# q split into half-precision parts in SBUF and turned by a DMA transpose

## The chip, the cores and the metric

One core of a Trainium2 chip runs the kernel: one program over the engines PE (matrix products), DVE (vector), ACT (activations), POOL (general) and SP, which here only issues DMAs. The metric is the time of one execution on the device in microseconds, as the median of several runs.

## The reference, cut to what matters

A cross attention and a selected feed-forward layer, both added to x. x is two sequences of 256 rows of 512, the context two of 512 rows of 512. There are 32 query heads of 128, and each of the 8 KV heads serves 4 of them.

```python
q = (layernorm(x) @ q_proj_w.T)            # 32 heads of 128
k, v = ctx @ k_proj_w.T, ctx @ v_proj_w.T  # 8 heads of 128
q = q_norm_w * q * rsqrt(mean(q*q) + eps)  # per head
k = k_norm_w * k * rsqrt(mean(k*k) + eps)
attn = softmax(q @ k.T / sqrt(128) + mask)
x = x + (attn @ v) @ o_proj_w.T
x = x + ffn(layernorm(x))                  # 512 x 512, rows and columns selected by cluster
```

Only the product of the two norm weights reaches the scores, as each score is a sum over the 128 places of a head. So it can be multiplied into q or into k.

## The kernel before, in words

Every float32 product is made of half-precision ones. A tile is split into a high part, its value rounded to fp16, and a low part, what the rounding left; three matmuls (high by high, high by low, low by high) give one product. The high part is written by ACT or POOL and the low part by DVE (`low_part`, L749: value times scale, minus high part) or POOL.

The first stage, up to about 108 us, projects K and V. It walks over 8 tiles of 128 context rows. Each K tile is normed by its rows, turned on PE (`k_turn`, L331, a transpose by the identity matrix) into a PSUM bank, and split from there: `k_part` (L562, ACT) writes the high part with the constant scale `K_SCALE`, `k_low` (L786, DVE) the low part. Beside that x is normed and turned, and the first three q tiles are made (`first_q_proj`, `first_q_turn`, `first_q_part`, `first_q_low`).

The second stage is the attention. It goes over 8 groups g (one KV head with its 4 query heads) and in each over 4 tiles tt of 128 queries, 32 *units* u = 4g + tt in all. In each unit the four heads h follow one another, and each engine has its own program with the same order of units and heads:

- PE (`group`, L443): `scores` of head h (3 matmuls, L407), and behind them a part of another unit's work: at h = 0 the second half of the product with V of unit u-2 (`pv`, L423) and the q turn (L469); at h = 1 the projection of the q tile v = u+3 (`q_proj`, L388, 12 matmuls); at h = 2 the output projection of unit u-2 (`o_proj`, L429, 12 matmuls); at h = 3 the first half of the product of unit u-1. With the turn left out these are 48 matmuls of 512 columns.
- DVE (`group`, L937): the masked maximum of each head's scores (`mask_max`, L918), the low part of the head before (`p_low`, L923), a scaled sum and its reciprocal (`inverse`, L908 and L911); at h = 1 the low part of the attention output (`attn_low`, L928) and that of q (`q_low`, L903); at h = 2 the sum of squares of the new q tile (`q_sum`); at h = 3 the residual sum (`add_out`) and the norm of the new q tile (`q_norm`, L895).
- ACT (`group`, L672): the exponential of each head (L662); at h = 1 the high part of the attention output (`attn_part`, L669) and, behind the exponential, that of q (`q_part`, L658); at h = 2 the squares of q; and the scaling and high part of weight pieces.
- POOL (`group`, L1179): the high part of each head's probabilities (`p_high`, L1170), which waits for the reciprocal; behind it at h = 0 and h = 2 the low part of a weight piece (`w_low`, L1115); at h = 2, ahead of that, the inverse root of the q sums (`inv_rms`, L1127 and L1130).
- SP (`group`, L275): for each head a DMA transpose of its split probabilities (`turn_probs`, L254, 128 x 1024 fp16), and loads of weight pieces, one whole group ahead.

A q tile passes like this: projected into the bank QP in unit u for v = u+3, squared, summed, normed into `normed` (float32, two sides). In unit u+1 PE turns it into the bank QTB, ACT and DVE split it there into `qT` with the scale `qk_w[:, 3:4]`, the product of the norm weights for each place of a head, one value per partition after the turn. Its scores come in unit u+3. The turn waits for the norm and for the split of the tile before it, which reads the same bank:

```python
if h == 0 and turns_q:
    pe.wait_ge(q_normed, v)
    pe.wait_ge(q_lo, v - 1)
    turn(QTB, normed[:, tt % 2]).then_inc(qT_done, 1)
```

The banks and buffers are fixed by hand: four banks for scores, QP, QTB, PV and OP; the order on each engine is the order of the program, and semaphores tie the engines together.

Of the kernel before, what the change touches and what calls it, by code (L numbers as in the profile page):

```python
# [14 lines left out]
ALU = mybir.AluOpType  # L15
# [42 lines left out]
def build(nc, x_d, ctx_d, mask_d, wq_d, wk_d, wv_d, wo_d, qw_d, kw_d, bias_d, cen_d, asg_d, out_d):  # L58
# [28 lines left out]
    with ExitStack() as ctx:  # L87
# [18 lines left out]
        qT = sb("qT", [P, 2, TT, N], F16)  # L106
# [48 lines left out]
        dense = stage[:, WK1].rearrange("p (t n) -> p t n", t=TT)  # L155

# [5 lines left out]
        QP, QTB, PV, OP = bank("q_proj"), bank("q_turn"), bank("pv"), bank("o_proj")  # L162
        V_BANK = (PV, OP)
# [34 lines left out]
        q_normed, q_hi, q_lo = sem("q_normed"), sem("q_hi"), sem("q_lo")  # L198

# [16 lines left out]

        block = ctx.enter_context(nc.Block())
# [3 lines left out]
        def _(sp):  # L221
# [10 lines left out]
            load_weights(stage[:, WK0], wk_d[0], wk_loaded[0])  # L232
            load_weights(stage[:, WV0], wv_d[0], wv_loaded[0])
# [9 lines left out]
            sp.dma_start(qk_w[:, 0:1], qw_d).then_inc(norm_w_loaded, 16)  # L243
            sp.dma_start(qk_w[:, 1:2], kw_d).then_inc(norm_w_loaded, 16)
# [29 lines left out]

            def group(g, first_group=False, last_group=False, last_load=False):  # L275
                for tt in range(TT):
                    u = TT * g + tt
                    for h in range(R):
# [20 lines left out]
        def _(pe):  # L299
# [88 lines left out]
            def q_proj(v, tt, q, parity):  # L388
                pe.wait_ge(q_normed, v)
                for c in range(C):  # L390
                    if tt == 0:
                        pe.wait_ge(wq_lo, C * q + c + 1)
                    for n, (a, b) in enumerate(PASSES):
                        last = nc.tensor.matmul(QP[:], xT[:, a, c, tt * P:(tt + 1) * P], w_parts[:, q_slot[parity], b, c],  # L394
                                                start=(c == 0 and n == 0), stop=(c == C - 1 and n == 2))
                last.then_inc(q_proj_done, 1)

            def scores(i, g, tt, h):
# [7 lines left out]
                for n, (a, s) in enumerate(PASSES):  # L406
                    last = nc.tensor.matmul(S[h][:], qT[:, a, tt, h * P:(h + 1) * P],  # L407
# [35 lines left out]
            def group(g, parity, first_group=False, last_group=False):  # L443

                for tt in range(TT):
# [3 lines left out]
                    turns_q = past(u, 1) and (not last_group or tt <= 1)  # L449
# [101 lines left out]
        def _(act):  # L551
# [38 lines left out]
            k_square(0, 1)  # L590
            k_part(0, 0)
# [26 lines left out]
            act.wait_ge(qk_w_ready, 1)  # L618
# [5 lines left out]
            def first_q_part(v):  # L624
                act.wait_ge(qT_done, v + 1)
                nc.scalar.activation(qT[:, HI, ds(v, 1)].rearrange("p o n -> p (o n)"), QTB[:], ACT.Copy,
                                     scale=qk_w[:, 3:4]).then_inc(q_hi, 1)
# [26 lines left out]
            def q_part(v, tt, bank):  # L654
                act.wait_ge(qT_done, v + 1)
                if past(v, TT):
                    act.wait_ge(scores_done, R * (v - TT) + R)
                nc.scalar.activation(qT[:, HI, tt], bank[:], ACT.Copy, scale=qk_w[:, 3:4]).then_inc(q_hi, 1)  # L658
# [13 lines left out]
            def group(g, parity, first_group=False, last_group=False):  # L672
                for tt in range(TT):
# [4 lines left out]
                    for h in range(R):  # L678
# [10 lines left out]
                        if h == 2 and has_v:  # L689
                            q_square(v, QP, (tt + 1) % 2)  # L690
# [9 lines left out]
                        if h == 1 and turns_q:  # L700
                            q_part(v - 1, (tt + 2) % TT, QTB)
# [46 lines left out]
        def _(dve):  # L748
# [500 lines left out]
```

## Time and profile before

| | us |
|---|---|
| median of 3 runs | 498.73 (497.96 to 499.0) |
| profiled execution, its own time | 497.14 |
| its span, first to last instruction | 495.3 |
| PE busy | 462.9 (93%) |
| DVE busy | 408.4 (82%) |
| ACT busy | 263.7 (53%) |
| POOL busy | 247.1 (50%) |
| mean granted clock of PE | 0.989 |

A busy time is the union of an engine's instructions over the span, so it says how full an engine is on average and not which wait ends last in a stage. The chain of work that ended last is made up of PE rows for 77% and of DVE rows for 13%. In a timeline a row gives the start in us from the span's beginning, the duration, the engine, the line, the operation and the tiles; in square brackets stands how long the engine was idle ahead of it and what released it.

### The profile page before, as it was taken

To read this page: it belongs to the slowest core of one execution; us is meant where nothing else is said; L and a number is where in the kernel's file an instruction comes from. 1 tells how busy PE (TensorE), PEld (TensorE's weight loads), DVE (VectorE), ACT (ScalarE), POOL (GpSimd) and SP (SyncE) were. 2 spreads that over 40 slices of the span, in tenths; PEclk is the share of its full clock that TensorE was granted. 3 is DMA by queue.
4 is the path that set the end of the run, shared out by engine and by line. 5 is a ranking of instruction groups with operands and counts; after the bars stand their busy time and mean duration, and the time that the engine had idled before them with its cause. 6 is when DMAs were issued, how large, how long until landed. Compare 5 with 4: busy or idle time off the path is not lost.

```text
span 495.3 us, 8860 instructions
## 1 busy us (share of the span) xinstructions
PE 462.9 (93%) x2245; PEld 218.6 (44%) x2245; DVE 408.4 (82%) x970; ACT 263.7 (53%) x562; POOL 247.1 (50%) x326
## 2 busy tenths in 40 slices
PE   3899999988889999999999999999999999976994
PEld 1355554543444444444444444444444444433442
DVE  5976665456889999999999989999998998997587
ACT  1344453265556666666666666566666656653211
POOL 6733332235565655566555556656555665643110
PEclk9999999998999999999999999999999999999999
DMA  8861001003867787677777676677766765655402
GB/s 270 323 211 45 0 30 54 0 3 81 174 128 150 142 148 148 147 149 143 149 150 144 141 147 154 132 149 151 145 141 144 157 130 106 99 95 98 73 0 87
DMA packets 149895, 61.11 MB, mean 123 GB/s; under 512 B 137008, under 2 KB 137136, under 8 KB 149744
## 3 DMA queue, kind: packets, MB, share of 16 engines
q1 hardware_dynamic: 149872, 60.84, 56.4%
q8 instruction: 10, 0.16, 0.1%
q14 instruction: 13, 0.11, 0.1%
HBM read 26.22 MB, written 1.05 MB: 55 GB/s over the span
## 4 chain that ended last, share of the span: by engine, by line
PE 77%; DVE 13%; issue 5%; POOL 2%; DMA 1%; ACT 1%; POOLq 0%; SPq 0%; DVEq 0%; ACTq 0%
PE o_proj L439 15%; PE q_proj L394 14%; PE scores L407 14%; PE pv L423 12%; PE scores L305 7%; PE o_proj L305 4%; PE pv L305 4%; PE q_turn L311 3%; DVE w_parts L751 3%; DVE stage L923 3%; DVE ring L918 2%; PE q_proj L305 2%; PE scores L311 1%; POOL rms L1130 1%; DMA stage<-in_wk 1%
## 5 line engine op out<-in xcount | busy, mean ns | idle before, releaser
L1170 POOL TENSOR_SCALAR stage<-ring,inv_total 128x512 f16<-128x512 f32 x128 | 88.5, 692 | 151.3 <-DVE inv_total L911 151.3
L662 ACT ACTIVATE ring<-ring,neg_max 128x512 f32<-128x512 f32 x128 | 92.4, 722 | 134.2 <-DVE neg_max L918 133.7
L923 DVE SCALAR_TENSOR_TENSOR stage<-ring,inv_total,stage 128x512 f16<-128x512 f32 x128 | 113.0, 883 | 7.7 <-POOL stage L1170 7.3
L918 DVE CUSTOM_DVE_ANT_0 ring<-scores,mask 128x512 f32<-128x512 f32 x128 | 88.0, 687 | 26.1 <-PE scores L407 23.5
L407 PE MATMUL scores<-kT,qT 128*128 (+1 forms) x384 | 103.8, 381 | 2.1 <-DVE normed L771 2.1
L439 PE MATMUL o_proj<-w_parts,attnT 128*128 128x512 f16 x384 | 90.2, 386 | 4.4 <-DVE attnT L751 4.4
L423 PE MATMUL pv<-ctx_mem,vals 128*128 128x512 f16 x384 | 93.0, 379 | 0.0
L1115 POOL TENSOR_TENSOR w_parts<-stage,w_parts 128x512 f16<-128x512 f32 (+1 forms) x68 | 81.4, 1198 | 0.6 <-issue 0.5
L394 PE MATMUL q_proj<-w_parts,xT 128*128 128x512 f16 x348 | 81.2, 384 | 0.0
L439 PEld LDWEIGHTS o_proj<-w_parts,attnT 128*128 128x128 f16 x384 | 37.9, 99 | 52.1 <-DVE attnT L751 5.9
L423 PEld LDWEIGHTS pv<-ctx_mem,vals 128*128 (+1 forms) x384 | 37.6, 98 | 45.1
L407 PEld LDWEIGHTS scores<-kT,qT 128*128 128x128 f16 x384 | 37.7, 98 | 40.7 <-DVE normed L771 2.4
L305 PE MATMUL scores<-w_parts,ctx_mem 128*128 128x512 f16 x192 | 46.8, 395 | 8.3 <-DVE w_parts L751 8.3
L394 PEld LDWEIGHTS q_proj<-w_parts,xT 128*128 128x128 f16 x348 | 34.5, 99 | 41.9 <-issue 1.8
L1130 POOL TENSOR_TENSOR rms<-ss_eps,neg_half 128x4 f32<-128x4 f32 x48 | 49.3, 1027 | 4.0
L767 DVE TENSOR_REDUCE ss<-squares 128x4 f32<-128x512 f32 x45 | 30.7, 682 | 17.4 <-ACT squares L560 17.4
L576 ACT ACTIVATE stage<-stage 128x512 f32<-128x512 f32 (+1 forms) x68 | 41.6, 617 | 0.0
L581 ACT CAST w_parts<-stage 128x512 f16<-128x512 f32 (+1 forms) x68 | 40.9, 604 | 0.0
L1127 POOL TENSOR_SCALAR ss_eps<-ss 128x4 f32<-128x4 f32 x48 | 9.6, 199 | 57.5 <-DVE ss L767 50.2
L305 PEld LDWEIGHTS scores<-w_parts,ctx_mem 128*128 (+1 forms) x192 | 19.0, 100 | 32.4 <-issue 9.7
L311 PE MATMUL q_turn<-ident,normed 128*128 128x128 f32 x132 | 20.9, 281 | 9.3 <-DVE normed L771 4.9
L560 ACT ACTIVATE squares<-scores 128x512 f32<-128x512 f32 x16 | 9.6, 597 | 32.8 <-PE scores L305 32.8
(93 smaller groups left out, 500.4 us busy)
## 6 DMA issues: line engine op xcount, KB each, us to landing
stage<-in_wq SPq DMA_DIRECT2D x36, 256.0 KB, 3.6
stage<-in_wo SPq DMA_DIRECT2D x32, 256.0 KB, 3.7
stage<-in_wk SPq DMA_DIRECT2D x8, 256.0 KB, 5.6
ctx_mem<-stage SPq DMA_TRANSPOSE x128, 3.1
stage<-in_wv SPq DMA_DIRECT2D x4, 256.0 KB, 6.0
ring<-in_wv SPq DMA_DIRECT2D x4, 256.0 KB, 7.4
acc<-in_x SPq DMA_DIRECT2D x1, 1024.0 KB, 10.7
stage<-in_ctx SPq DMA_DIRECT2D x1, 1024.0 KB, 4.8
```

The costliest lines, as they stand in the source:

```text
L305: last = nc.tensor.matmul(out, lhs(a, c), w[:, b, c], start=(c == 0 and n == 0), stop=(c == C - 1 and n == 2))
L394: last = nc.tensor.matmul(QP[:], xT[:, a, c, tt * P:(tt + 1) * P], w_parts[:, q_slot[parity], b, c], start=(c == 0 and n == 0), stop=(c == ...
L407: last = nc.tensor.matmul(S[h][:], qT[:, a, tt, h * P:(h + 1) * P], kT[:, s, b * TB:(b + 1) * TB, ds(g, 1), :].rearrange("p t o k -> p t ( ...
L423: last = nc.tensor.matmul(PV[:], vals[:, a, b * TB + k, ds(g, 1), :].rearrange("p o d -> p (o d)"), pT[:, tt % 2, s, k], start=(k == 0 and ...
L439: last = nc.tensor.matmul(OP[:], attnT[:, a, h * P:(h + 1) * P], w_parts[:, o_slot[parity], s, h], start=(h == 0 and n == 0), stop=(h == R ...
L576: nc.scalar.activation(at, at, ACT.Copy, scale=W_SCALE).then_inc(scaled_sem, 1)
L662: nc.scalar.activation(ring[:, h], ring[:, h], ACT.Exp, bias=neg_max[:, h:h + 1], scale=-1.0, accum_out=total[:, h:h + 1]).then_inc(exp_re ...
L918: nc.vector.tensor_tensor_reduce(ring[:, h], S[h][:], mask[:, tt % QB], 1.0 / S_SCALE, BIG, ALU.add, ALU.min, neg_max[:, h:h + 1]).then_in ...
L923: nc.vector.scalar_tensor_tensor(probs[:, h, LO], ring[:, h], inv_total[:, h:h + 1], probs[:, h, HI], ALU.mult, ALU.subtract).then_inc(p_l ...
L1115: nc.gpsimd.tensor_tensor(at(LO), stage[:, src, ds(k * N, N)], at(HI), ALU.subtract).then_inc(lo_sem, 1)
L1130: nc.gpsimd.tensor_tensor(rms[:, side], ss_eps[:, side], neg_half[:], ALU.pow).then_inc(rms_sem, 1)
L1170: nc.gpsimd.tensor_scalar(probs[:, h, HI], ring[:, h], inv_total[:, h:h + 1], 1.0, ALU.mult, ALU.mult).then_inc(p_hi, 1)
```

## The change

Three edits go together.

First, the steady q tiles are split before they are turned. ACT writes the high part and DVE the low part of `normed` (float32, in SBUF) into `q_parts` (fp16, in a block of the stage memory that is free by then), with a constant scale. Then SP issues one DMA transpose that turns both parts, 128 x 1024 fp16, into `qT`, whose layout changes for it. PE's turn in each unit goes, and PE waits for the landing instead of the low part. ACT's split moves from h = 1 to h = 0. The first three tiles keep their turn on PE.

Second, the product of the norm weights is applied to K: `k_part` and `k_low` take `qk_w[:, 3:4]` as scale. The two weight vectors are loaded, and their product made, at the beginning of the kernel.

Third, with QTB free, `q_proj` alternates between QP and QTB, and waits for the norm of the tile before the last one.

```diff
-        qT = sb("qT", [P, 2, TT, N], F16)
+        qT = sb("qT", [P, TT, 2, N], F16)
+        qT_runs = qT[:].rearrange("p t s (h q) -> p t (s h) q", h=R)
...
+        q_parts = stage[:, WK1, 0:2 * N].bitcast(F16).rearrange("p (b s n) -> p b s n", b=2, s=2)
...
+        Q_BANK = (QP, QTB)
...
             load_weights(stage[:, WK0], wk_d[0], wk_loaded[0])
+            sp.dma_start(qk_w[:, 0:1], qw_d).then_inc(norm_w_loaded, 16)
+            sp.dma_start(qk_w[:, 1:2], kw_d).then_inc(norm_w_loaded, 16)
             load_weights(stage[:, WV0], wv_d[0], wv_loaded[0])
...
+            def turn_q(v, tt, side):
+
+                split = held(sp, v + 1)
+                sp.wait_ge(ctx1_loaded, 16)
+                sp.wait_ge(q_lo, split)
+                sp.dma_start_transpose(qT_runs[:, tt], q_parts[:, side].rearrange("p s n -> p (s n)")
+                                       ).then_inc(q_landed[tt], 16)
...
                         turn_probs(R * u + h, u, tt, h)
+                        if h == 0 and turns_q:
+                            turn_q(u + 2, (tt + 2) % TT, tt % 2)
...
             def q_proj(v, tt, q, parity):
-                pe.wait_ge(q_normed, v)
+                pe.wait_ge(q_normed, 3 if isinstance(v, int) and v == 3 else v - 1)
+                if isinstance(v, int) and v == 4:
+                    pe.wait_ge(q_lo, 3)
...
-                        last = nc.tensor.matmul(QP[:], xT[:, a, c, tt * P:(tt + 1) * P], w_parts[:, q_slot[parity], b, c],
+                        last = nc.tensor.matmul(Q_BANK[(tt + 1) % 2][:], xT[:, a, c, tt * P:(tt + 1) * P], w_parts[:, q_slot[parity], b, c],
...
-                    pe.wait_ge(q_lo, u + 1)
+                    if first_group and tt < 3:
+                        pe.wait_ge(q_lo, u + 1)
+                    else:
+                        pe.wait_ge(q_landed[tt], q_landings(g, tt))
...
-                        if h == 0 and turns_q:
-                            pe.wait_ge(q_normed, v)
-                            pe.wait_ge(q_lo, v - 1)
-                            turn(QTB, normed[:, tt % 2]).then_inc(qT_done, 1)
...
-                                     TR[half][:], ACT.Copy, scale=K_SCALE).then_inc(k_hi, 1)
+                                     TR[half][:], ACT.Copy, scale=qk_w[:, 3:4]).then_inc(k_hi, 1)
...
-                nc.scalar.activation(qT[:, HI, tt], bank[:], ACT.Copy, scale=qk_w[:, 3:4]).then_inc(q_hi, 1)
+            def q_high(v, g, tt, side):
+
+                act.wait_ge(q_normed, v + 1)
+                if past(v, 5):
+                    act.wait_ge(q_landed[tt], q_landings(g, tt))
+                nc.scalar.activation(q_parts[:, side, HI], normed[:, side], ACT.Copy,
+                                     scale=Q_SCALE * HEAD ** 0.5).then_inc(q_hi, 1)
...
-                        if h == 1 and turns_q:
-                            q_part(v - 1, (tt + 2) % TT, QTB)
+                        if h == 0 and turns_q:
+                            q_high(v - 1, g, tt, tt % 2)
...
-                low_part(at(LO), TR[half][:], K_SCALE, at(HI)).then_inc(k_lo, 1)
+                low_part(at(LO), TR[half][:], qk_w[:, 3:4], at(HI)).then_inc(k_lo, 1)
...
+            dve.wait_ge(norm_w_loaded, 32)
+            nc.vector.tensor_tensor(qk_w[:, 2:3], qk_w[:, 0:1], qk_w[:, 1:2], ALU.mult).then_inc(qk_w_step, 1)
+            dve.wait_ge(qk_w_step, 1)
+            nc.vector.tensor_scalar(qk_w[:, 3:4], qk_w[:, 2:3], -K_SCALE, None, ALU.mult).then_inc(qk_w_ready, 1)
+            dve.wait_ge(qk_w_ready, 1)
             k_sum(0, 0)
...
-                low_part(qT[:, LO, tt], bank[:], qk_w[:, 3:4], qT[:, HI, tt]).then_inc(q_lo, 1)
+                low_part(q_parts[:, side, LO], normed[:, side], Q_SCALE * HEAD ** 0.5,
+                         q_parts[:, side, HI]).then_inc(q_lo, 1)
```

## Rows read from the trace of the kernel before

**Rows 1.** Busy times of one stretch: us, each engine's busy us (instructions), clock, DMA share, GB/s

```profile
238.00:284.00 46.00, 46.00 (x222) 21.58 (x221) 42.12 (x106) 29.61 (x65) 26.80 (x34) 1.00 0.69 144
```

**Rows 2.** Timeline of PE, around one unit

```profile
267.67 0.62 PE L311 MATMUL q_turn<-ident,normed 128*128 128x128 f32 x4
268.12 0.81 PE L407 MATMUL scores<-kT,qT 128*128 x3
...
278.49 0.62 PE L311 MATMUL q_turn<-ident,normed 128*128 128x128 f32 x4
```

**Rows 3.** Timeline of DVE, over the same unit

```profile
268.43 0.75 DVE L923 SCALAR_TENSOR_TENSOR stage<-ring,inv_total,stage 128x512 f16<-128x512 f32 x1 [0.24 <-POOL stage L1170]
...
270.15 0.69 DVE L751 SCALAR_TENSOR_TENSOR attnT<-pv,attnT 128x512 f16<-128x512 f32 x1
270.75 1.24 DVE L923 SCALAR_TENSOR_TENSOR stage<-ring,inv_total,stage 128x512 f16<-128x512 f32 x1
...
272.17 0.73 DVE L751 SCALAR_TENSOR_TENSOR qT<-q_turn,qk_w,qT 128x512 f16<-128x512 f32 x1
...
274.02 0.74 DVE L923 SCALAR_TENSOR_TENSOR stage<-ring,inv_total,stage 128x512 f16<-128x512 f32 x1
...
274.87 0.17 DVE L911 RECIPROCAL inv_total<-total 128x1 f32<-128x1 f32 x1
275.56 0.69 DVE L918 CUSTOM_DVE_ANT_0 ring<-scores,mask 128x512 f32<-128x512 f32 x1 [0.53 <-PE scores L407]
...
279.24 0.75 DVE L923 SCALAR_TENSOR_TENSOR stage<-ring,inv_total,stage 128x512 f16<-128x512 f32 x1 [0.24 <-POOL stage L1170]
```

**Rows 4.** Timeline of POOL, over the same unit

```profile
270.29 1.16 POOL L1115 TENSOR_TENSOR w_parts<-stage,w_parts 128x512 f16<-128x512 f32 x1
272.45 0.69 POOL L1170 TENSOR_SCALAR stage<-ring,inv_total 128x512 f16<-128x512 f32 x1 [1.01 <-DVE inv_total L911]
275.22 0.69 POOL L1170 TENSOR_SCALAR stage<-ring,inv_total 128x512 f16<-128x512 f32 x1 [2.08 <-DVE inv_total L911]
...
277.25 1.28 POOL L1115 TENSOR_TENSOR w_parts<-stage,w_parts 128x512 f16<-128x512 f32 x1
```

**Rows 5.** Timeline of DVE and POOL, in the first unit of a later group

```profile
203.49 0.75 DVE L923 SCALAR_TENSOR_TENSOR stage<-ring,inv_total,stage 128x512 f16<-128x512 f32 x1
...
210.10 0.16 DVE L911 RECIPROCAL inv_total<-total 128x1 f32<-128x1 f32 x1
...
212.49 1.16 POOL L1115 TENSOR_TENSOR w_parts<-stage,w_parts 128x512 f16<-128x512 f32 x1
...
214.35 0.75 DVE L923 SCALAR_TENSOR_TENSOR stage<-ring,inv_total,stage 128x512 f16<-128x512 f32 x1 [0.30 <-POOL stage L1170]
```

**Rows 6.** Instructions by line: line, engine, operation, tiles, count, busy us, mean ns, idle

```profile
L751 DVE SCALAR_TENSOR_TENSOR ctx_mem<-stage,ctx_mem 128x512 f16<-128x512 f32 (+1 forms) x8 | 5.5, 682 | 5.2 <-ACT ctx_mem L553 5.2
```

**Rows 7.** Timeline of ACT, over the unit of rows 2 to 4

```profile
269.45 0.59 ACT L669 ACTIVATE attnT<-pv 128x512 f16<-128x512 f32 x1
```

**Rows 8.** The transposes of line L260: ns min/median/max, starts; landing

```profile
L260 SPq DMA_TRANSPOSE ctx_mem<-stage x128: 1231/1233/2163, 115.6 to 467.8; - x128
...
DMA to landing us min/median/max: 3.0/3.1/4.8
```

**Rows 9.** Timeline of SP and DVE: the norm weights' load and product

```profile
29.18 0.43 SPq L244 DMA_DIRECT2D qk_w<-in_k_norm  x1
...
72.83 0.15 DVE L854 TENSOR_TENSOR qk_w<-qk_w 128x1 f32<-128x1 f32 x1
73.02 0.15 DVE L856 TENSOR_SCALAR qk_w<-qk_w 128x1 f32<-128x1 f32 x1
```

**Rows 10.** Timeline of PE and DVE, in the first units of the attention

```profile
124.36 0.66 PE L311 MATMUL q_turn<-ident,normed 128*128 128x128 f32 x4 [2.70 <-DVE normed L771]
...
131.63 0.69 DVE L918 CUSTOM_DVE_ANT_0 ring<-scores,mask 128x512 f32<-128x512 f32 x1 [0.92 <-PE scores L407]
...
138.42 0.75 DVE L923 SCALAR_TENSOR_TENSOR stage<-ring,inv_total,stage 128x512 f16<-128x512 f32 x1 [0.50 <-POOL stage L1170]
```

More of the change, by code:

```diff
@@ L198, in build @@
         q_normed, q_hi, q_lo = sem("q_normed"), sem("q_hi"), sem("q_lo")
+        q_landed = [sem(f"q_landed{tt}") for tt in range(TT)]
         scores_done, max_ready, exp_ready = sem("scores_done"), sem("max_ready"), sem("exp_ready")
@@ L215, in landings, with q_landings @@
             return 16 * (2 * g + tt // 2 + 1)
+        def q_landings(g, tt):
+            return 16 * (g + 1 if tt == 3 else g)
         block = ctx.enter_context(nc.Block())
@@ L277, in group @@
                     u = TT * g + tt
+                    turns_q = past(u, 1) and (not last_group or tt <= 1)
                     for h in range(R):
@@ L406, in scores @@
                 for n, (a, s) in enumerate(PASSES):
-                    last = nc.tensor.matmul(S[h][:], qT[:, a, tt, h * P:(h + 1) * P],
+                    last = nc.tensor.matmul(S[h][:], qT[:, tt, a, h * P:(h + 1) * P],
                                             kT[:, s, b * TB:(b + 1) * TB, ds(g, 1), :].rearrange("p t o k -> p t (o k)"),
@@ L448, in group @@
                     has_v = not last_group or tt == 0
-                    turns_q = past(u, 1) and (not last_group or tt <= 1)
                     prev = (g, tt - 1) if tt >= 1 else (g - 1, TT - 1)
                     prev2 = (g, tt - 2) if tt >= 2 else (g - 1, tt + 2)
-                    pe.wait_ge(q_lo, u + 1)
+                    if first_group and tt < 3:
+                        pe.wait_ge(q_lo, u + 1)
+                    else:
+                        pe.wait_ge(q_landed[tt], q_landings(g, tt))
                     for h in range(R):
@@ L590, in _ @@
             k_square(0, 1)
+            act.wait_ge(qk_w_ready, 1)
             k_part(0, 0)
@@ L625, in first_q_part @@
                 act.wait_ge(qT_done, v + 1)
-                nc.scalar.activation(qT[:, HI, ds(v, 1)].rearrange("p o n -> p (o n)"), QTB[:], ACT.Copy,
-                                     scale=qk_w[:, 3:4]).then_inc(q_hi, 1)
+                nc.scalar.activation(qT[:, ds(v, 1), HI].rearrange("p o n -> p (o n)"), QTB[:], ACT.Copy,
+                                     scale=Q_SCALE * HEAD ** 0.5).then_inc(q_hi, 1)
             with act.Fori(LN_TILES, T - 1) as t:
@@ L652, in q_square @@
                 nc.scalar.activation(squares[:, side], bank[:], ACT.Square).then_inc(q_sq, 1)
[L654 to L657, printed above, removed]
-                nc.scalar.activation(qT[:, HI, tt], bank[:], ACT.Copy, scale=qk_w[:, 3:4]).then_inc(q_hi, 1)
+            def q_high(v, g, tt, side):
[3 more added lines that the diff above has]
+                nc.scalar.activation(q_parts[:, side, HI], normed[:, side], ACT.Copy,
+                                     scale=Q_SCALE * HEAD ** 0.5).then_inc(q_hi, 1)
             def exponentials(i, h):
@@ L896, in q_norm, with q_low @@
                 dve.wait_ge(q_rms, v + 1)
-                if past(v, 2):
-                    dve.wait_ge(qT_done, v - 1)
                 scale_rows(side, bank, normed[:, side]).then_inc(q_normed, 1)
-            def q_low(v, tt, bank):
+            def q_low(v, side):
                 dve.wait_ge(q_hi, v + 1)
-                low_part(qT[:, LO, tt], bank[:], qk_w[:, 3:4], qT[:, HI, tt]).then_inc(q_lo, 1)
+                low_part(q_parts[:, side, LO], normed[:, side], Q_SCALE * HEAD ** 0.5,
+                         q_parts[:, side, HI]).then_inc(q_lo, 1)
             def inverse(i, h):
@@ L965, in group @@
                         if h == 3 and has_v:
-                            q_norm(v, (tt + 1) % 2, QP)
+                            q_norm(v, (tt + 1) % 2, Q_BANK[tt % 2])
                         if h == 1 and turns_q:
-                            q_low(v - 1, (tt + 2) % TT, QTB)
+                            q_low(v - 1, tt % 2)
                         if last_group:
```

14 lines of the change are left out of this document (3 added, 11 removed).

## The prediction, made before the change was run

> **What bounds the kernel now.** I read the stretches first. In the attention part PE is busy for 46.00 of 46.00 us at granted clock 1.00, DVE for 42.12, POOL for 26.80, ACT for 29.61 [rows 1]. So PE looks like the bound, and its timeline gives the period of one unit (one tile of 128 queries for one KV head): the q turn starts at 267.67 and again at 278.49, 10.82 us later, with no idle time between [rows 2]. The turn itself holds PE for 268.12 - 267.67 = 0.45 us; the other 48 matmuls need 10.82 - 0.45 = 10.37 us.
>
> If that were all, a unit would fall to 10.37 us. But the second reading, DVE beside POOL, shows a loop that is almost as long and does not go through PE. Follow one unit from the low part of the fourth head, at 268.43 [rows 3]. DVE then works without an idle row to the reciprocal of head 2, at 274.87 for 0.17, so until 275.04: 6.61 us. That reciprocal releases POOL's high part of head 2 at 275.22 [rows 4], behind which POOL has the root of the q sums, the weight low part (277.25, 1.28 us) and the high part of head 3. DVE's next low part of head 3 waits for that one and starts at 279.24 [rows 3]: 4.20 us after 275.04. The loop is 6.61 + 4.20 = 10.81 us, PE's own period.
>
> That is no accident. DVE does wait for PE in it: 0.53 us before the maximum of head 3, at 275.56 [rows 3]. The wait pushes the low part of head 2 back until it lies over the start of POOL's weight low part, which then takes 1.28 us. In a unit where the two don't overlap, it takes 1.16, and from the reciprocal's end (210.10 + 0.16) to the low part at 214.35 there are 4.09 us [rows 5]. So 0.53 us of waiting for PE costs the loop 4.20 - 4.09 = 0.11 us, and only that much comes back when PE is no longer late: 6.61 + 4.09 = 10.70. The first unit of each group has 0.16 us more on DVE (203.49 to 210.26 is 6.77) [rows 5], now absorbed in the slack towards PE; over four units 0.04. The loop without PE is 10.74 us.
>
> **The change part by part.** *PE loses the turn*: 0.45 us a unit off PE, which makes it 10.37. What is late next is the DVE-POOL loop; POOL's work in it is unchanged.
>
> *DVE's q low part* reads two SBUF tiles and an immediate in place of PSUM and a per-partition scale. Now it takes 0.73 us [rows 3]. The nearest row with two SBUF inputs and an immediate is the context low part, 682 ns [rows 6]. Gain 0.05 us a unit, if POOL does not disturb it. The bounds are 0.68 (nothing disturbs it) and 1.24, which the low part of head 0 takes at 270.75 because POOL's weight low part is running (270.29 to 271.45): it ends 0.54 us after that, and an undisturbed one takes 0.75 [rows 3, 4]. I take 0.68, because of the order: the q low part starts at 272.17, and POOL's high part of head 1 only at 272.45 [rows 3, 4], as that waits for the reciprocal just ahead of the q low part. POOL is the one that waits, some 0.3 us, and it ends near 273.5, ahead of the low part of head 1 at 274.02 [rows 3], which needs it.
> The Trainium skill (SBUF — State Buffer, "Who interferes with whom") says that a VectorE instruction with two SBUF inputs contends with a GpSimd instruction that reads SBUF, and that the one issued first blocks the other wholly; the rows agree so far (1.24 beside 0.75, 1.28 beside 1.16). By that rule this edit gives POOL and DVE a new place to collide in every unit: it is the slower rival below.
>
> *ACT's q high part* moves from behind the exponential of head 1 to behind that of head 0, so ahead of the cast of a weight piece and of the attention part. The latter took 0.59 us for the same shape, ended at 270.04 [rows 7], and DVE took it up at 270.15 [rows 3]. The move makes it 0.5 to 0.6 us later. The cast it also delays would end near 270.1, ahead of POOL's weight low part at 270.29 [rows 4]. The cover for DVE: its next instruction, the low part of head 0, would start at 270.75 but is held by POOL until about 271.25 (it ends at 271.99, an undisturbed one takes 0.75). 0.50 us are free, so the cost is 0 to 0.1; and in the new loop DVE reaches the maximum of head 0 earlier against POOL, and with it ACT starts earlier. I take 0. If POOL did not hold the low part, this edit would cost up to 0.6.
>
> *The DMA transpose.* SP has one more to issue a unit: 1.23 us [rows 8], behind a wait for the q low part. What stands behind it on SP is one weight load, for a slot needed a group later, and the transpose of head 1, whose low part comes some 2 us after the q low part; so at most some 0.5 us late, for a product half a unit off. It lands in 3.1 (at most 4.8) us [rows 8], and its scores run almost two units later. The DMA share is 0.69 now [rows 1]; if all of that were the four transposes, a fifth would make it 0.86. Cost 0. The cover is the distance from the last low part of a unit, 268.43, to its product, which PE starts behind the scores of head 3 that DVE takes up at 275.56 [rows 3]: 7 us against 0.75 + 1.2 + 3.1; if it were gone, PE would wait for what is over.
>
> *Two banks for q*, and PE's wait on q_normed one tile older: nothing waits there now; 0. *Norm weights on K*: high and low parts of K with a per-partition scale, about 0.05 us longer each (0.73 against 0.68 [rows 3, 6]), 16 times each, under a PE that is full in that stage; 0. *The weights' product* moves to DVE's start, ahead of the first sum of squares: two instructions of 0.15 us, 0.19 apart [rows 9], 0.4 us on DVE's chain there; where they stood, nothing is gained. Their loads stand ahead of the first V weights on SP, 0.43 us each [rows 9]: 0 to 0.9, I take 0, as the four K pieces ahead still have to land and be split.
>
> *First units.* Here the turn makes PE wait 2.70 us for DVE's norm at 124.36, and PE's projection behind it comes so late that DVE waits 0.92 us at 131.63 [rows 10]. With the turn gone PE is about 3 us earlier, and that wait goes: -1.0 with the shorter q low part. The other wait of that sort lies in the steady part.
>
> **The sum.** From 138.42 [rows 10] on there are 27 units of 10.82 us before the last group drops its projections. New: 10.74 - 0.05 = 10.69; 27 x 0.13 = 3.5. 3.5 + 1.0 - 0.4 = 4.1 us. The profiled execution took 497.14 us (span 495.3, and 1.8 around it), the median is 498.73, 1.6 higher; I take the difference off the median: 494.6.
>
> **Rivals.**
> 1. *PE sets the pace after all*: 10.37 a unit, 27 x 0.45 = 12.2, with the start 12.8: 485.9. For it: PE's full rows. Against: the loop through POOL holds no PE row.
> 2. *The loop keeps its length*: DVE's part grows by what the waits give back (attention part late by 0.1, q low part at 0.75 or more): 10.82, and the start's 0.6: 498.1, and down to 497.7 or up to 499.7 with the start's bounds.
> 3. *Slower: the q low part loses to POOL.* If POOL's high part of head 1 gets in first, DVE's q low part is held for it: 0.69 long, of which the last 0.20 does not hold (271.45 against 271.25), so 0.49 on DVE's stretch that nothing covers: 10.69 + 0.49 = 11.18, 27 x 0.36 = 9.7 slower, less 0.6: 507.8. A hold of half that gives 501.2. It decides from the point where the q low part starts more than 0.28 us later against the reciprocal than now (272.17 to 272.45); the wait for ACT's high part could do that, but that one is now done long before.
> 4. *The transpose or the clock*: landings past the 7 us, or a lower clock since PE would idle 0.3 us a unit, where it now never stops at clock 1.00 [rows 1]. A landing at the longest time seen, 4.8, still leaves about 0.3 us. If it decides, 0.2 to 0.4 us a unit (27 units: 5.4 to 10.8) on top of the forecast: 500 to 505.4.
>
> **How the numbers follow.** Forecast 0.60 (492.5 to 497), rival 1 0.06, rival 2 0.15, rival 3 0.13, rival 4 0.06. About 0.2%, 1 us, is what a measurement of this kernel can tell. Faster: 0.60 + 0.06 and a small part of rival 2: 0.68; same 0.13; slower 0.19. Both signs have weight, so the range goes from 489.5 (beyond the forecast's own range towards rival 1) to 500.0 (rival 2 whole and the mildest of 3 and 4); what is left out is the rest of rivals 1, 3 and 4, under 0.2.
>
> **What would show it.** In the changed profile: units of 10.65 to 10.7 us; PE with some 0.3 us idle a unit, ahead of the o projection, for DVE's attention low part; no DVE wait before the maximum of head 3, but one of about 0.6 before the low part of head 3, for POOL; the q low part at 0.68 and POOL's high part of head 1 at about 1.0. Wrong if the q low part is near 1.2, if PE is still without idle time, or if the loop has a new row between its 6.6 us on DVE and the 4.1 us behind POOL.

## The result, and the profile after

The changed kernel takes 492.38 us (median of 4 runs, 490.95 to 493.68); the kernel before, in the same runs, 498.35 (495.84 to 499.0). The ratio is 0.9885, with a 95% interval of 0.985 to 0.992: faster by a little over 1%, 6.0 us between the medians. The forecast was 494.6, with a range of 489.5 to 500.0. The profiled execution of after took 491.9 us (span 490.0, mean granted clock 0.983); that of before 497.14 (495.3, 0.989). The readings below explain these 5.3 us of span.

The stretch of [rows 1] after the change, with the same columns:

```profile
238.00:284.00 46.00, 45.47 (x209) 19.95 (x208) 42.14 (x110) 28.59 (x64) 27.45 (x35) 1.00 0.87 171
```

PE is no longer full: 45.47 of 46.00. The DMA share went from 0.69 to 0.87, where the bound in the prediction was 0.86, and the clock stayed at 1.00. PE's timeline, answering [rows 2]:

```profile
264.91 2.75 PE L415 MATMUL q_proj<-w_parts,xT 128*128 128x512 f16 x12
267.50 0.81 PE L428 MATMUL scores<-kT,qT 128*128 x3
268.41 2.76 PE L460 MATMUL o_proj<-w_parts,attnT 128*128 128x512 f16 x12
...
275.55 2.75 PE L415 MATMUL q_turn<-w_parts,xT 128*128 128x512 f16 x12
```

The turn is gone; L415 writes the two banks by turns (q_proj, q_turn). From one projection to the next are 275.55 - 264.91 = 10.64 us. The o projection starts 0.91 us after the scores ahead of it, where the projection follows the scores of 264.27 after 0.64: some 0.27 us idle in each unit. DVE over the unit, answering [rows 3]:

```profile
265.77 0.75 DVE L943 SCALAR_TENSOR_TENSOR stage<-ring,inv_total,stage 128x512 f16<-128x512 f32 x1 [0.50 <-POOL stage L1190]
...
267.67 0.69 DVE L772 SCALAR_TENSOR_TENSOR attnT<-pv,attnT 128x512 f16<-128x512 f32 x1
268.27 1.06 DVE L943 SCALAR_TENSOR_TENSOR stage<-ring,inv_total,stage 128x512 f16<-128x512 f32 x1
...
269.51 0.67 DVE L772 SCALAR_TENSOR_TENSOR stage<-normed,stage 128x512 f16<-128x512 f32 x1
...
272.15 0.16 DVE L931 RECIPROCAL inv_total<-total 128x1 f32<-128x1 f32 x1
272.40 0.69 DVE L938 CUSTOM_DVE_ANT_0 ring<-scores,mask 128x512 f32<-128x512 f32 x1
...
273.62 0.74 DVE L943 SCALAR_TENSOR_TENSOR stage<-ring,inv_total,stage 128x512 f16<-128x512 f32 x1
...
276.40 0.75 DVE L943 SCALAR_TENSOR_TENSOR stage<-ring,inv_total,stage 128x512 f16<-128x512 f32 x1 [0.50 <-POOL stage L1190]
```

The four L943 rows are the low parts of heads 3, 0, 2 and again 3. The maximum of head 3 at 272.40 has no bracket: the wait of 0.53 us for PE is gone. The only wait left is the one for POOL, 0.50 us, ahead of the low part of head 3. The loop reads as in the prediction: 265.77 to the reciprocal's end at 272.31 is 6.54 us, from there to 276.40 is 4.09, together 10.63. The 24 units of the loop take 10.64 on the mean (first group's end, 159.33, to 414.76), against 10.82 before. POOL, answering [rows 4]:

```profile
269.79 0.95 POOL L1190 TENSOR_SCALAR stage<-ring,inv_total 128x512 f16<-128x512 f32 x1 [1.01 <-DVE inv_total L931]
272.50 0.69 POOL L1190 TENSOR_SCALAR stage<-ring,inv_total 128x512 f16<-128x512 f32 x1 [1.76 <-DVE inv_total L931]
273.28 0.19 POOL L1147 TENSOR_SCALAR ss_eps<-ss 128x4 f32<-128x4 f32 x1
273.56 1.01 POOL L1150 TENSOR_TENSOR rms<-ss_eps,neg_half 128x4 f32<-128x4 f32 x1
274.54 1.16 POOL L1135 TENSOR_TENSOR w_parts<-stage,w_parts 128x512 f16<-128x512 f32 x1
275.67 0.69 POOL L1190 TENSOR_SCALAR stage<-ring,inv_total 128x512 f16<-128x512 f32 x1
```

The high part of head 1 (269.79) lies under DVE's q low part of 0.67 us (269.51) and takes 0.95 instead of 0.69: POOL is the one that waits, and nobody waits for it. The weight low part takes 1.16, not the 1.28 of [rows 4].

**Units outside the loop.** The program repeats units 4 to 27 in a loop. The first group (units 0 to 3) and the last one (28 to 31) are written out. Unit 28, on DVE and POOL:

```profile
422.48 0.74 DVE L943 SCALAR_TENSOR_TENSOR stage<-ring,inv_total,stage 128x512 f16<-128x512 f32 x1
424.13 0.69 DVE L792 TENSOR_TENSOR normed<-q_proj,rms 128x512 f32<-128x512 f32 x1 [0.64 <-POOL rms L1150]
...
422.55 1.54 POOL L1150 TENSOR_TENSOR rms<-ss_eps,neg_half 128x4 f32<-128x4 f32 x1
```

Here the low part of head 2 starts 0.07 us before POOL's root; in the loop it starts 0.06 us after it (273.62 and 273.56). The root takes 1.54 instead of 1.01, DVE waits 0.64 us for it ahead of the norm, and the unit takes 11.17 us, where before's takes 10.81. What differs is on DVE: from the start of the reciprocal of head 2 to that of the maximum of head 3 are 0.25 us in the loop (272.15 to 272.40) and 0.12 in unit 28 (421.14 to 421.26), while POOL's high part of head 2 follows that reciprocal after 0.35 and 0.36. Why DVE goes on earlier there is not shown.

**Where the 5.3 us come from**, by the starts of the low part of head 3 and the rows in between:

| stretch | before | after | difference |
|---|---|---|---|
| to PE's row at 105.01 and 105.26 | 105.01 | 105.26 | +0.25 |
| from there to the scores behind the q projection at 113.0 | 11.95 | 10.33 | -1.62 |
| from there to the low part of head 3, unit 1 | 21.46 | 20.42 | -1.04 |
| units 2 and 3 | 21.74 | 23.32 | +1.58 |
| 24 units of the loop | 259.71 | 255.43 | -4.28 |
| unit 28 | 10.81 | 11.17 | +0.36 |
| the rest, to the span's end | 64.6 | 64.1 | -0.5 |

The second line is not the change's. In it the same 12 matmuls of the q projection take 4.11 us in before and 2.75 in after; over 113 to 125 us the granted clock reads 0.89 in before and 1.00 in after, and full pace is the 2.4 GHz level, half pace the 1.2 GHz level. In the 14 profiled executions of this study this row takes anything from 2.75 to 4.25, in kernels of both layouts: two copies that keep before's q path show 2.75 and 3.75, copies of after show 2.75, 3.37, 3.88 and 4.25. In unit 2 a stretch at half pace works against after:

```profile
138.66 4.35 PE L460 MATMUL o_proj<-w_parts,attnT 128*128 128x512 f16 x12 [2.32 <-DVE attnT L772]
```

After 2.32 us of idle time, 12 matmuls take 4.35 us in place of 2.76; 138 to 160 us has a clock of 0.92, where before has 1.00 there. DVE then waits for PE, and this changes the order in unit 2, where POOL's root is not held:

```profile
143.80 0.69 DVE L938 CUSTOM_DVE_ANT_0 ring<-scores,mask 128x512 f32<-128x512 f32 x1 [1.24 <-PE scores L428]
143.80 1.01 POOL L1150 TENSOR_TENSOR rms<-ss_eps,neg_half 128x4 f32<-128x4 f32 x1
```

### The profile page after: what moved, and what is told of

Its sections match the earlier page's. It is cut to its first block, busy times and chain, and to the rows that moved or that the text cites. A ratio compares the mean times of both kernels' runs of the same rounds, so it can differ in the third digit from the quotient of the medians.

```text
span 490.0 us, 8642 instructions
## 1 busy us (share of the span) xinstructions
PE 454.3 (93%) x2129; PEld 204.8 (42%) x2129; DVE 404.5 (83%) x970; ACT 261.5 (53%) x562; POOL 252.1 (51%) x326
## 4 chain that ended last, share of the span: by engine, by line
DVE 37%; PE 25%; issue 21%; ACT 10%; POOL 3%; DMA 1%; DVEq 1%; ACTq 1%; POOLq 0%; SPq 0%
DVE stage L943 15%; DVE ring L938 9%; PE scores L324 7%; PE o_proj L460 4%; PE o_proj L324 4%; PE pv L324 3%; ACT stage L678 3%; ACT w_parts L600 3%; ACT attnT L690 3%; DVE w_parts L772 2%; DVE inv_total L931 2%; PE q_proj L324 2%; PE scores L428 2%; DVE acc L954 1%; DVE total L928 1%
## 5 line engine op out<-in xcount | busy, mean ns | idle before, releaser
L1190 POOL TENSOR_SCALAR stage<-ring,inv_total 128x512 f16<-128x512 f32 x128 | 96.7, 755 | 139.5 <-DVE inv_total L931 139.5
L943 DVE SCALAR_TENSOR_TENSOR stage<-ring,inv_total,stage 128x512 f16<-128x512 f32 x128 | 106.8, 834 | 14.1 <-POOL stage L1190 14.1
L460 PE MATMUL o_proj<-w_parts,attnT 128*128 128x512 f16 x384 | 93.2, 395 | 10.4 <-DVE attnT L772 9.1
L1135 POOL TENSOR_TENSOR w_parts<-stage,w_parts 128x512 f16<-128x512 f32 (+1 forms) x68 | 78.7, 1157 | 1.0 <-issue 1.0
L460 PEld LDWEIGHTS o_proj<-w_parts,attnT 128*128 128x128 f16 x384 | 36.3, 101 | 66.6 <-DVE attnT L772 19.8
L1150 POOL TENSOR_TENSOR rms<-ss_eps,neg_half 128x4 f32<-128x4 f32 x48 | 50.4, 1049 | 4.0
L415 PE MATMUL q_proj<-w_parts,xT 128*128 128x512 f16 x180 | 41.3, 379 | 0.0
L415 PE MATMUL q_turn<-w_parts,xT 128*128 128x512 f16 x168 | 38.5, 379 | 0.0
L415 PEld LDWEIGHTS q_proj<-w_parts,xT 128*128 128x128 f16 x180 | 17.6, 98 | 21.0
```

The costliest lines, as they stand in the source:

```text
L415: last = nc.tensor.matmul(Q_BANK[(tt + 1) % 2][:], xT[:, a, c, tt * P:(tt + 1) * P], w_parts[:, q_slot[parity], b, c], start=(c == 0 and n ...
L460: last = nc.tensor.matmul(OP[:], attnT[:, a, h * P:(h + 1) * P], w_parts[:, o_slot[parity], s, h], start=(h == 0 and n == 0), stop=(h == R ...
L943: nc.vector.scalar_tensor_tensor(probs[:, h, LO], ring[:, h], inv_total[:, h:h + 1], probs[:, h, HI], ALU.mult, ALU.subtract).then_inc(p_l ...
L1135: nc.gpsimd.tensor_tensor(at(LO), stage[:, src, ds(k * N, N)], at(HI), ALU.subtract).then_inc(lo_sem, 1)
L1150: nc.gpsimd.tensor_tensor(rms[:, side], ss_eps[:, side], neg_half[:], ALU.pow).then_inc(rms_sem, 1)
L1190: nc.gpsimd.tensor_scalar(probs[:, h, HI], ring[:, h], inv_total[:, h:h + 1], 1.0, ALU.mult, ALU.mult).then_inc(p_hi, 1)
```

## The experiments

The theory: DVE and POOL bound a unit together. From DVE's low part of head 3 to the reciprocal of head 2 are 6.54 us, from there through POOL's chain back to the low part 4.09; PE needs 10.37 and has 0.27 us to spare. Rival A: PE still sets the pace, and the gaps in its timeline belong to a bound of its own. Rival B: DVE alone is the bound (42.1 of 46 us busy). Where no range is given, a time below is that of one execution; those of before taken beside them went from 495.3 to 499.9 us, so the argument goes by the length of a unit more than by the total.

**How much PE has to spare.** One and three extra matmuls of 512 columns in each unit (0.216 us each, from 12 in 267.50 - 264.91), into the bank that the q projection overwrites next:

```diff
                         pe.wait_ge(wq_lo, C * q + c + 1)
+                    for _ in range(1 if c == 0 else 0):      # 3 in the second kernel
+                        nc.tensor.matmul(Q_BANK[(tt + 1) % 2][:], xT[:, HI, c, tt * P:(tt + 1) * P],
+                                         w_parts[:, q_slot[parity], HI, c], start=True, stop=True)
```

> The changed kernel with one matmul of 512 columns more on PE in each unit, ahead of the q projection and overwritten by it: PE needs 10.37 + 0.22 = 10.59 us a unit. Theory (the loop of DVE and POOL sets the unit at 10.64, PE idles): still 10.64 a unit, 491 to 493.5 us. Rival (PE sets the pace and its idle time is only an effect of order): 10.86 a unit, 27 x 0.22 = 5.8 more, 498.

> The same with three such matmuls: PE needs 10.37 + 0.65 = 11.02 us a unit. Theory: PE is now the longer one, 11.02 a unit, 27 x 0.38 = 10.3 more, 502. Rival (PE's work adds up with the loop): 11.29 a unit, 27 x 0.65 = 17.5 more, 509.5. If PE had far more room than I think: no change, 492.

With one, 491.45 us and units of 10.647: nothing. With three, 500.63 us, and units of 11.01 once the lead of PE is used up (mean of the 24: 10.96). PE is full again, and before's wait is back:

```profile
238.00:284.00 46.00, 46.00 (x215) 20.86 (x214) 39.29 (x106) 29.20 (x65) 28.75 (x34) 1.00 0.85 171
```

```profile
266.60 0.69 DVE L941 CUSTOM_DVE_ANT_0 ring<-scores,mask 128x512 f32<-128x512 f32 x1 [0.77 <-PE scores L431]
```

The first fence is the stretch of [rows 1] in the kernel with three, the second its maximum of head 3 on DVE's timeline, which waits 0.77 us for PE. 0.22 us on PE are free and 0.65 cost 0.37, so PE's slack is between 0.22 and 0.28: rival A is out.

**Whether POOL is in the loop.** Half of the weight low part that POOL has between the root and the high part of head 3 is left out, once in after and once in before:

```diff
-                at = lambda s: w_parts[:, slot, s, ds(k, 1)].rearrange("p o n -> p (o n)")
-                nc.gpsimd.tensor_tensor(at(LO), stage[:, src, ds(k * N, N)], at(HI), ALU.subtract).then_inc(lo_sem, 1)
+                at = lambda s: w_parts[:, slot, s, ds(k, 1), 0:n].rearrange("p o n -> p (o n)")
+                nc.gpsimd.tensor_tensor(at(LO), stage[:, src, ds(k * N, n)], at(HI), ALU.subtract).then_inc(lo_sem, 1)   # n = N // 2 at h == 2
```

> The changed kernel in which POOL writes only half of the columns of the weight low parts that it makes at head 2 (the other half is left out, so the product misses it). POOL's chain from the reciprocal of head 2 to the high part of head 3 gets about 0.6 us shorter. Theory: DVE's wait of 0.50 ahead of the low part of head 3 goes, the loop would be 10.14, PE takes over: 10.37 a unit, 27 x 0.27 = 7.3 less, 485. Rival (DVE alone sets the unit): 10.64, 492.

> The kernel before with the same half left out on POOL. Theory: PE's 10.82 a unit is what binds there, so nothing is won: 10.82, within 1 us of the kernel before. Rival (the loop of DVE and POOL set the unit in the kernel before too, and PE's turn was hidden): 10.3 to 10.5 a unit, 8 to 13 us less.

After falls to 485.04 us, with units of 10.41 on the mean; before stays at 497.8 with units of 10.82 (the unedited kernel took 498.7 beside it). So the same 0.49 us on POOL (1.16 to 0.67) is worth 0.24 us a unit behind the change and nothing ahead of it, and with it gone PE is the bound. That rules out rival B, as DVE's work is the same. POOL in the shortened kernel, and DVE's low part of head 3, which waits no longer:

```profile
269.71 1.01 POOL L1150 TENSOR_TENSOR rms<-ss_eps,neg_half 128x4 f32<-128x4 f32 x1
270.69 0.67 POOL L1135 TENSOR_TENSOR w_parts<-stage,w_parts 128x256 f16<-128x256 f32 x1
271.34 0.69 POOL L1190 TENSOR_SCALAR stage<-ring,inv_total 128x512 f16<-128x512 f32 x1
...
272.06 0.75 DVE L943 SCALAR_TENSOR_TENSOR stage<-ring,inv_total,stage 128x512 f16<-128x512 f32 x1
```

**Whether the order of the root and the low part of head 2 decides.** A memset of 128x128 on POOL delays the root past the low part's start in every unit:

```diff
+                if ss_sem is q_ss and side < 2:
+                    nc.gpsimd.memset(tick[:], 0.0)
                 pool.wait_ge(eps_sem, n + 1)
```

> The changed kernel with one small instruction more on POOL in each unit of the steady part, a memset of 128x128 (0.2 us) of a tile that nothing reads, ahead of the root of the q sums. Theory: there the root starts 0.06 us ahead of DVE's low part of head 2 (273.56 to 273.62), which so far decides who is held; started 0.1 us later it is the one held, as in the straight-line unit where it takes 1.54 us in place of 1.01: units of 11.1 to 11.3, 24 x 0.53 = 12.7 slower, about 504.5. Rival (POOL's chain just grows by the memset): 10.75 to 10.85 a unit, 2.5 to 5 slower, 494.5 to 497.

507.96 us, and units of 11.33, a little more than expected and far from the rival. The root now begins behind the low part of head 2 (269.98 on DVE) and takes 1.54 us, as in unit 28:

```profile
269.89 0.20 POOL L1151 MEMSET tick<- 128x128 f32 x1
270.06 1.54 POOL L1153 TENSOR_TENSOR rms<-ss_eps,neg_half 128x4 f32<-128x4 f32 x1
271.58 1.16 POOL L1136 TENSOR_TENSOR w_parts<-stage,w_parts 128x512 f16<-128x512 f32 x1
...
269.98 0.74 DVE L944 SCALAR_TENSOR_TENSOR stage<-ring,inv_total,stage 128x512 f16<-128x512 f32 x1
```

The unit grew by 0.68: 0.53 is the root's, the rest is what the memset moves it. 24 units of that are 16.4 us, against 15.6 in the total. The change alone is 0.06 us away from this.

**The small parts of the change.** One bank for q instead of two; the q high part of ACT at h = 1, as before; and before with the norm weights on K alone (there the weights are also loaded at the beginning, and q gets a constant scale):

```diff
-Q_BANK = (QP, QTB)
+Q_BANK = (QP, QP)
...
-                pe.wait_ge(q_normed, 3 if isinstance(v, int) and v == 3 else v - 1)
+                pe.wait_ge(q_normed, v)
```

```diff
-                        if h == 0 and turns_q:
+                        if h == 1 and turns_q:
                             q_high(
```

```diff
-                                     TR[half][:], ACT.Copy, scale=K_SCALE)
+                                     TR[half][:], ACT.Copy, scale=qk_w[:, 3:4])
...
-                low_part(at(LO), TR[half][:], K_SCALE, at(HI))
+                low_part(at(LO), TR[half][:], qk_w[:, 3:4], at(HI))
```

> The changed kernel with the q projections back in one bank and PE's wait for the norm of the tile before. Theory (nothing waits there): units of 10.64, 491.5 to 493. Rival (the second bank carries part of the gain, as PE's projection now runs ahead of DVE's norm): PE would wait ahead of the q projection, units of 10.8 or more, 496 and up.

> The changed kernel with ACT's high part of q back behind the exponential of head 1, so that the attention part is early again. Theory: the low part of head 0 is held by POOL's weight low part until the same moment either way, so 10.64 a unit, 491 to 493. Rival (the late attention part lengthens DVE's stretch): 10.5 to 10.55 a unit, 2.5 to 4 less, 488 to 489.5.

> The kernel before with one part of the change alone: the norm weights applied to K and loaded at the beginning; q is turned on PE and split from PSUM as before, with a constant scale. Theory: units of 10.82 (PE), the first attention scores 0.2 to 0.3 us later for the product at DVE's start; within 1 us of the kernel before. Rival (the shorter q low part alone shortens the loop): 10.75 or less a unit, 2 us less.

One bank: 492.96 us, units of 10.658. ACT's part at h = 1: 492.23 us, units of 10.645. Norm weights on K alone: 499.62 us against a median of 497.47 (7 runs, 495.31 to 499.65) for before, units of 10.820. None of the three moves the unit, as the prediction had it. The total of the last is 2.2 above the median and not within 1 us of it, but inside the spread of before. Its q low part already takes 0.67 us and not 0.73, and wins nothing while PE is full. What is left as the cause of the gain is the turn's removal, with the shorter q low part; these two were not run apart from each other.

**Moving work from POOL to ACT.** If POOL's chain of 4.09 us is the bound, the high part of head 3 can go to ACT (29 of 46 us busy):

```diff
+            def p_high_last(i, g, tt):
...
+                nc.scalar.activation(probs[:, h, HI], ring[:, h], ACT.Copy, scale=inv_total[:, h:h + 1]).then_inc(p_hi, 1)
...
-                        p_high(i, g, tt, h)
+                        if h < R - 1:
+                            p_high(i, g, tt, h)
```

> The changed kernel with the high part of head 3's probabilities on ACT in place of POOL; all that it computes stays. It no longer stands behind the root and the weight low part. Theory: DVE's wait of 0.50 us ahead of the low part of head 3 goes, the loop would be 10.1 to 10.2, PE takes over at 10.37 to 10.42 a unit, 24 to 27 x 0.25 = 6 to 7 less: 485 to 486.5. Rival (ACT is too full there and its exponential of head 0 gets late): 10.6 or more, 491 and up.

485.5 us (483.48 to 486.81), ratio to before 0.974 (0.969 to 0.979): the fastest kernel here that leaves no work out. The units take 10.41 us and PE is at 45.94 of 46.00. In its DVE timeline no wait for POOL is left between 260 and 274 us; the two waits of one unit are short ones for ACT:

```profile
272.23 0.15 DVE L937 TENSOR_SCALAR total<-total 128x1 f32<-128x1 f32 x1 [0.22 <-ACT ring L683]
273.75 0.69 DVE L781 SCALAR_TENSOR_TENSOR attnT<-pv,attnT 128x512 f16<-128x512 f32 x1 [0.38 <-ACT attnT L697]
```

**The units outside the loop.** First a memset of 128x128 on DVE ahead of the low part of head 2 in these units, to let the root go first; then the same on top of the kernel with ACT's high part, with the norm product in one instruction (the second diff):

```diff
+                        if h == 3 and has_v and (first_group or last_group):
+                            nc.vector.memset(tick[:], 0.0)
                         if past(i, 1):
                             p_low(i - 1, (h + 3) % R)
```

```diff
-            nc.vector.tensor_tensor(qk_w[:, 2:3], qk_w[:, 0:1], qk_w[:, 1:2], ALU.mult).then_inc(qk_w_step, 1)
...
+            nc.vector.tensor_scalar(qk_w[:, 3:4], qk_w[:, 0:1], qk_w[:, 1:2], -K_SCALE, ALU.mult, ALU.mult).then_inc(qk_w_ready, 1)
```

> The changed kernel with one small instruction more on DVE ahead of the low part of head 2, a memset of 128x128 of a tile that nothing reads, but only in the units outside the loop (the first group and the first unit of the last). There the low part of head 2 starts just ahead of the root of the q sums on POOL and holds it (1.54 us in place of 1.01). Theory: 0.1 us later it no longer does, and those units fall from 11.17 to 10.6 to 10.8; the units in the loop stay at 10.64; 1.0 to 1.6 us less in all where PE's clock does not differ. Rival (the units outside the loop are longer for PE's lower clock or for want of overlap): 11.2 or 0.1 more.

> The changed kernel with head 3's high part on ACT, the small DVE instruction of the units outside the loop, and the product of the norm weights in one DVE instruction in place of two. Theory: units of 10.41 as with the first of the three alone, the units outside the loop 10.4 to 10.6 in place of 10.88, DVE's first sum of squares 0.3 to 0.6 us earlier: 1 to 2.5 less than that kernel's 485.5: 483 to 484.5. Rival (PE's clock, which falls after long waits, decides the units outside the loop): 485 to 486.

Both theories miss. After with the memset: 492.87 us, unit 28 still 11.19, as the rival had it, though not for the rival's causes, as the last run shows. The combination: 486.24 us (485.89 to 486.5), ratio 0.977 (0.974 to 0.981), unit 28 at 10.91, not better than ACT's high part alone. DVE and POOL in unit 28 of the first:

```profile
423.32 0.17 DVE L980 MEMSET tick<- 128x128 f32 x1
423.40 0.63 DVE L944 SCALAR_TENSOR_TENSOR stage<-ring,inv_total,stage 128x512 f16<-128x512 f32 x1
...
423.34 1.56 POOL L1153 TENSOR_TENSOR rms<-ss_eps,neg_half 128x4 f32<-128x4 f32 x1
```

The memset moved the low part by only 0.08 us, and the root was still held, though it starts 0.06 us ahead of the low part, as in the loop. Either the memset holds it, or the margin is too thin. So a reduction of 128x128 in its place, which takes longer:

```diff
-                            nc.vector.memset(tick[:], 0.0)
+                            nc.vector.tensor_reduce(tick[:], ident[:], AX.X, ALU.add)
```

> The changed kernel with a reduction of 128x128 elements on DVE (its result goes nowhere, one SBUF input) ahead of the low part of head 2 in the units outside the loop (1 to 3 and 28), in place of the memset that was tried there and that the low part of head 2 followed after only 0.08 us. Theory 'order': those units take 11.17 us because the low part of head 2 starts just ahead of POOL's root, which is then held for 1.54 us instead of 1.01; a reduction of some 0.2 us in front lets the root start first, the root takes about 1.0, and unit 28 and units 2 and 3 fall towards 10.7 to 10.9; total 491.5 to 492.4. Rival 'the unlooped code is longer for another cause': unit 28 stays at 11.17 or grows by the reduction's 0.2, whatever the root takes. Units inside the loop stay at 10.64 by both.

489.51 us; before took 495.93 beside it, some 2 us less than in the other runs, so the units are the better measure. Units 2, 3 and 28 take 10.63, 10.64 and 10.63, as those in the loop do and a little less than expected:

```profile
421.48 0.27 DVE L980 TENSOR_REDUCE tick<-ident 128x1 f32<-128x128 f32 x1
421.67 0.74 DVE L944 SCALAR_TENSOR_TENSOR stage<-ring,inv_total,stage 128x512 f16<-128x512 f32 x1
...
421.55 1.01 POOL L1153 TENSOR_TENSOR rms<-ss_eps,neg_half 128x4 f32<-128x4 f32 x1
```

The root starts 0.12 us ahead of the low part and takes 1.01: the order is the cause, and an instruction of 0.27 us on DVE whose result nobody reads makes unit 28 0.54 us shorter (11.17 to 10.63). In this run PE also idles for 1.87 us and not 2.32 ahead of the o projection of unit 2, and the matmuls behind take 2.76. The half-pace stretch of after is a cost of its own: in the kernel with one extra matmul, which lacks it, units 2 and 3 take 11.16 and 11.17, with the root held in both, where after takes 11.85 and 11.47. What foiled the memset stays open. The reduction wasn't run together with ACT's high part.

## Why the prediction was right, and where it was off

*What bounds the kernel before, and next*: shown. PE and the DVE-POOL loop were of one length; with PE relieved the loop decides, and PE's slack is what it was said to be, 10.64 - 10.37 = 0.27. Shortening POOL does nothing ahead of the change and 0.24 us a unit behind it.

*The loop's length*: 10.69 forecast, 10.64 measured. The part behind POOL is 4.09, as read from [rows 5]; the q low part 0.67 for 0.68, with POOL's high part of head 1 giving way (0.95); the part on DVE 6.54 for 6.56. The term that was most off is the first unit of each group: 0.16 us forecast there, but it shows as 10.67 against 10.63 in the others, which is 0.03 of the 0.05 us a unit; 0.02 are the part on DVE. 0.05 us in 24 units are 1.2 us, the difference between 24 x 0.13 = 3.1 and the measured 4.28.
By the Trainium skill (SBUF — State Buffer, "Who interferes with whom") the one of the two that is issued first blocks the other: the trace agrees at the low part of head 0 (1.06 beside 0.75) and at POOL's high part of head 1 (0.95 beside 0.69). It agrees at the root only where DVE comes first (1.54 beside 1.01): where the root was 0.06 us ahead, DVE's low part of head 2 was not held and took its usual 0.74.

*ACT's q high part, the transposes, the two banks, the weights on K*: all costed at nothing. For ACT's part, the banks and the weights a run of each shows it. DVE's attention low part comes as late as forecast (PE idles 0.27 us ahead of the o projection), and the low part behind it is still held by POOL. The transposes were not run by themselves; in the loop, at a DMA share of 0.87, no row waits for a landing. In the first units PE does wait once for a transpose of the probabilities:

```profile
129.06 1.46 PE L444 MATMUL pv<-ctx_mem,vals 128*128 128x512 f16 x6 [1.65 <-DMA ctx_mem<-stage]
```

The DMA share over 125 to 138 us is 1.02 there, 0.77 before. But that transpose, issued at 125.72, landed after 3.1 us, against 3.2 for the same one in before (issued at 127.06): PE waits because it comes to this product 2.91 us earlier (131.97 before). DVE waits nowhere for PE behind it up to the end of unit 1, so it cost nothing that shows. Other transposes between 120 and 140 us landed after up to 5.1 us (3.7 in before), and no engine waited for them.

*First units*: -1.0 forecast, -1.04 measured, through unit 1, and by the steps forecast: DVE's wait of 0.92 us is gone and the q low part is shorter. Behind it a step failed. The sum took 10.82 to 10.69 from 138.42 on for all 27 units, as if the loop's order held wherever a unit is written. But three of these, 2, 3 and 28, aren't looped, and with the root held such a unit takes 11.16 or 11.17. Together they cost 1.9 us, where -0.4 was forecast. About 1.0 of the 1.9 is the half-pace stretch of this one execution (23.32 against 11.16 + 11.17): in its unit 2 (11.85) the wait of 1.24 us for PE is the cost and the root isn't held, and in unit 3 (11.47) it is held again.

*The start*: +0.4 forecast. The product's first instruction takes 0.56 us there, not the 0.15 of [rows 9], beside a POOL that is busy from 12.08 to 16.24 (DVE's timeline of after):

```profile
14.53 0.56 DVE L824 TENSOR_TENSOR qk_w<-qk_w 128x1 f32<-128x1 f32 x1
15.12 0.15 DVE L826 TENSOR_SCALAR qk_w<-qk_w 128x1 f32<-128x1 f32 x1
15.31 0.69 DVE L788 TENSOR_REDUCE ss<-squares 128x4 f32<-128x512 f32 x1
```

The sum of squares is 0.81 us later (15.31 against 14.50). Only 0.25 of it is left at 105 us in this pair: the cost was twice the forecast where it arises and less further on. The 0.25 is itself uncertain, as the q projection ahead of that row starts at 102.67 in after and between 102.43 and 103.39 in its copies with the same start, and at 102.42 in before and 102.17 in its copy. With the product in one instruction the sum starts at 14.76, and the total doesn't show it.

*The sum*: a gain of 4.1 us forecast, 5.3 measured on the profiled pair and 6.0 between the medians. The loop gave 1.2 more than its share, and units 2, 3 and 28 took back 2.3 more than forecast. The q projection at 113 us, which fell in a half-pace stretch in before's execution and not in after's, makes 1.6 of the profiled pair's difference. The last stretch of the table gave 0.5 that was not in the forecast and whose cause stays open. So the mechanism and the size of the loop were right, but that the total came so near is partly luck: terms of 1 to 2 us that the sum did not have went both ways. Since the rows at half pace vary between executions of the same code, the medians hold some of them too, how much isn't known. 492.38 lies 0.1 below the forecast's own range (492.5 to 497), on the faster side of it. PE's pace (485.9) needs POOL out of the loop, as the kernel with ACT's high part shows at 485.5. The slower rivals did not come: the loop got shorter, the q low part took 0.67, no landing held the loop up, and the clock there stayed at 1.00. What a collision in every unit costs, the memset on POOL shows at 507.96.

## What to carry to other kernels

When the engine that looks full is relieved, look first for the loop through two other engines that is as long; its length without the waits for the full engine, and not those waits, tells how much it will give (here 0.53 us of waiting a unit, and 0.18 gained). Then move work out of that loop: the turn's removal with the shorter q low part gave 0.18 us a unit, and one high part moved from POOL to ACT another 0.23. Where two engines start within a tenth of a microsecond of each other, read the order in every copy of the code, also in the units written out ahead of and behind a loop.

## What was not expected of the hardware

An instruction on POOL of 128x4 elements takes 1.54 us instead of 1.01 when DVE's instruction with two SBUF inputs starts 0.07 us ahead of it, and 1.01 when it starts 0.06 us behind; in the second case DVE's takes 0.74, its usual time, though both run side by side. So here POOL's later start is punished and DVE's is not, and 0.13 us of order decide 0.53 us. A DVE instruction of 128x1 elements with two SBUF inputs took 0.56 us under POOL's copies (12.08 to 16.24), the next one, with one input, 0.15 under the same copies, and the first takes 0.15 in [rows 9]; that POOL is the cause there was not tested.

After 2.32 and 3.22 us of idle time (units 2 and 29) PE's next 12 matmuls took 4.35 and 4.45 us, at the lower of its two levels (1.2 and 2.4 GHz) for most of it; after 1.87 and 2.69 us, in the last experiment, they took 2.76. The length of the idle time alone does not decide: in the kernel with the memset on POOL they took 2.76 after 2.33 us, and after 3.17 us they took 4.05 in before and 2.76 in its copy with the norm weights on K. An idle time of 0.27 us in every unit changed nothing at clock 1.00.
